# A graph-attention layer: transposed adjacency and z get two buffers each, and the aggregation of a tile is issued bank by bank between other products

## The diff under test

`z` gets one buffer per tile of the pair, so that `scale_rows` waits for the `add_x` of the same tile of the pair before. In the usual run (`run.exact` is off, one adjacency part) the transposed adjacency alternates between two of the three parts of `adjT`, its transpose waits for the aggregation two pairs back, and SyncE issues it in the step before, behind the transposes of the sums. TensorE's order becomes P1, P5, P6, P2, bank 0 of tile 0's aggregation (8 matmuls), P7, P3, bank 1 of tile 0's aggregation (8 matmuls), P4, tile 1's aggregation (both banks).

```diff
-        z = sb("z", [P, D], F32)
+        z = sb("z", [P, 2, D], F32)
...
+        def adjT_parts(run, k):
+            return slice(0, ADJ_PARTS) if run.exact else slice(k % 2, k % 2 + 1)
...
                 def turn_adj(i, k):
                     queue_ready()
                     adj_converted(run, i, k)
-                    if k >= 1:
+                    if run.exact and k >= 1:
                         sp.wait_ge(sig.agg_u_done, done(run, i, k - 1))
+                    elif k >= 2:
+                        sp.wait_ge(sig.agg_u_done, done(run, i, k - 2))
+                    turned = adjT_parts(run, k)
                     sp.dma_start_transpose(
-                        adjT[:, 0:run.parts, :, :, :].rearrange("p a t c r -> p (a t c) r"),
+                        adjT[:, turned, :, :, :].rearrange("p a t c r -> p (a t c) r"),
...
-                    if live(k - 2):
-                        turn_adj(i, k - 2)
                     if live(k - 3):
                         store(i, k - 3, 1)
...
                     if live(k + 1):
                         turn_sums(i, k + 1)
+                    if live(k - 1):
+                        turn_adj(i, k - 1)
                     if live(k + 3) and k + 3 >= 2:
...
# add_x, elu_exp, elu: z[:, :] becomes z[:, t, :]
...
                     dve.wait_ge(agg_done, done(run, i, k))
                     if t == 0:
                         dve.wait_ge(sig.factor_ready, done(run, i, k))
-                    if 2 * k + t >= 1:
-                        dve.wait_ge(sig.sum_ready, tile_done(run, i, k, t) - 1)
-                    dve.tensor_tensor(z[:, :].rearrange("p (h f) -> p h f", f=F),
+                    if k >= 1:
+                        dve.wait_ge(sig.sum_ready, tile_done(run, i, k - 1, t))
+                    dve.tensor_tensor(z[:, t, :].rearrange("p (h f) -> p h f", f=F),
...
                     multiply(t_left[:, :], A12, M2, False, sig.p2_done)
+
+                def project_second_half(i, k):
                     pe.wait_ge(sig.mixed_seeded, done(run, i, k))
                     m_ready(k, M7)
-                    multiply(u_bank, F5, M7, False, sig.p7_done)
-
-                def project_second_half(i, k):
+                    multiply(u_left[:, k % 2, :], F5, M7, False, sig.p7_done)
                     pe.wait_ge(sig.rest_turned, done(run, i, k, 32))
                     m_ready(k, M3)
                     multiply(mixed[:, :], F7, M3, False, sig.p3_done)
+
+                def project_last(i, k):
                     pe.wait_ge(sig.c22_added, done(run, i, k))
                     m_ready(k, M4)
                     multiply(u_left[:, k % 2, :], A22, M4, False, sig.p4_done)
...
-                def aggregate(i, k, t, done_sem):
-                    if t == 0:
+                def aggregate(i, k, t, halves, done_sem):
+                    if t == 0 and 0 in halves:
                         pe.wait_ge(sig.adj_turned, done(run, i, k, 16))
...
-                    if 2 * k + t >= 1:
+                    if 0 in halves and 2 * k + t >= 1:
                         pe.wait_ge(sig.z_ready, tile_done(run, i, k, t) - 1)
...
-                                for half in range(2):
+                                for half in halves:
...
-                    last.then_inc(done_sem, 1)
+                    if 1 in halves:
+                        last.then_inc(done_sem, 1)
...
                     if live(k - 2):
-                        aggregate(i, k - 2, 0, sig.agg_t_done)
+                        aggregate(i, k - 2, 0, (0,), sig.agg_t_done)
                     if live(k):
                         project_second_half(i, k)
                     if live(k - 2):
-                        aggregate(i, k - 2, 1, sig.agg_u_done)
+                        aggregate(i, k - 2, 0, (1,), sig.agg_t_done)
+                    if live(k):
+                        project_last(i, k)
+                    if live(k - 2):
+                        aggregate(i, k - 2, 1, (0, 1), sig.agg_u_done)
```

More of the change, by code:

```diff
@@ L374, in step @@
                     if k in range(LOOP_FROM, LOOP_FROM + UNROLL):
-                        for count in (done(run, i, k), done(run, i, k + 1), done(run, i, k - 3),
+                        for count in (done(run, i, k), done(run, i, k + 1), done(run, i, k - 2 if run.exact else k - 3),
                                       tile_done(run, i, k - 3, 1), tile_done(run, i, k - 2, 0),
@@ L378, in step @@
                             sp.compute_val(count)
-                        for back in (1, 2):
-                            sp.compute_val(exact_done(i, k - back, 2) if run.exact else done(run, i, k - back, 2))
-                    if live(k - 2):
-                        turn_adj(i, k - 2)
+                        sp.compute_val(exact_done(i, k - 1, 2) if run.exact else done(run, i, k - 1, 2))
                     if live(k - 3):
@@ L500, in add_x @@
                     pool.wait_ge(sig.elu_ready, tile_done(run, i, k, t))
-                    pool.tensor_tensor(x_ring[:, k % RING, t, :], x_ring[:, k % RING, t, :], z[:, :], ALU.add).then_inc(
+                    pool.tensor_tensor(x_ring[:, k % RING, t, :], x_ring[:, k % RING, t, :], z[:, t, :], ALU.add).then_inc(
                         sig.sum_ready, 1)
@@ L646, in elu_exp @@
                         act.wait_ge(sig.elu_ready, tile_done(run, i, k, t) - 1)
-                    act.activation(g[:, :], z[:, :], ACT.Relu, scale=-1.0).then_inc(sig.g_neg_ready, 1)
+                    act.activation(g[:, :], z[:, t, :], ACT.Relu, scale=-1.0).then_inc(sig.g_neg_ready, 1)
                     act.wait_ge(sig.g_neg_ready, tile_done(run, i, k, t))
@@ L937, in elu @@
                     dve.wait_ge(sig.g_exp_ready, tile_done(run, i, k, t))
-                    dve.scalar_tensor_tensor(out=z[:, :], in0=g[:, :], scalar=-1.0, in1=z[:, :], op0=ALU.add,
+                    dve.scalar_tensor_tensor(out=z[:, t, :], in0=g[:, :], scalar=-1.0, in1=z[:, t, :], op0=ALU.add,
                                              op1=ALU.max).then_inc(sig.elu_ready, 1)
@@ L1096, in aggregate @@
                             for part in range(2):
-                                for half in range(2):
-                                    last = pe.matmul(agg[:, half, :], adjT[:, adj_part, t, c, :],
+                                for half in halves:
+                                    last = pe.matmul(agg[:, half, :], adjT[:, adjT_parts(run, k).start + adj_part, t, c, :],
                                                      wh[:, k // PER_BATCH % 2, part, c, half * BANK:(half + 1) * BANK],
```

## The program it belongs to

```python
# B, N, D = 32, 512, 1024;  H, F = 16, 64
h = maximum(layernorm(x), 0)
Wh = (h @ W).reshape(B, N, H, F)                 # one 1024 x 1024 weight
e = leaky_relu(Wh1 + Wh2)                        # per row and head, from Wh and a
att = softmax(where(adj == 0, NEG_INF, e))       # e does not depend on the column
h_prime = (att * adj) @ Wh                       # so: row factor * (adj @ Wh)
return x + elu(h_prime)
```

## The kernel as it stood

| | |
|---|---|
| median of the runs | 1753.53 us |
| profiled execution, its own time | 1752.75 us |
| its span in the profile | 1750.9 us |
| TensorE (PE) busy, matmuls | 1640.2 us (94%), 7426 |
| VectorE (DVE) busy | 1539.4 us (88%) |
| ScalarE (ACT) busy | 1053.8 us (60%) |
| GpSimd (POOL) busy | 836.5 us (48%) |
| SyncE's DMA queue, share of the 16 DMA engines | 74.6% |
| granted TensorE clock, mean | 0.984 |
| VectorE idle before `scale_rows` (L931), all / released by GpSimd's `add_x` (L501) | 119.0 / 105.3 us |
| TensorE idle before aggregation matmuls (L1098), all / released by the transposed adjacency | 17.9 / 13.9 us |
| one transpose of the adjacency, issue to landing | 3.9 us |

### Its profile

One profiled execution on the slowest core, in us unless ns is written; L12 is line 12 of the kernel. 1 busy time (PEld: TensorE's weight loads), 2 busy tenths in 40 slices (PEclk: granted clock), 3 DMA queues, 4 the chain that ended last, 5 costly groups with the idle time before them and its releaser, 6 DMA issues.

```text
span 1750.9 us, 24406 instructions
## 1 busy us (share of the span) xinstructions
PE 1640.2 (94%) x7426; PEld 719.8 (41%) x7426; DVE 1539.4 (88%) x2077; ACT 1053.8 (60%) x1544; POOL 836.5 (48%) x1163
## 2 busy tenths in 40 slices
PE   2699999999999999999999999999999999999993
PEld 1244444444444444444444444444444444444441
DVE  7689999899898889989988989988989898999972
ACT  4355566666665666666656666665666666666652
POOL 1044454454455355455445445544445545554533
PEclk9899999999999999999999999999999999999997
DMA  5586777887887887888788688769778777867751
GB/s 198 115 180 150 175 172 179 197 189 174 191 197 166 181 199 167 179 196 191 173 183 189 173 196 195 168 180 197 163 184 199 186 170 199 197 163 186 175 127 68
DMA packets 593338, 309.25 MB, mean 177 GB/s; under 512 B 542864, under 2 KB 542864, under 8 KB 593040
## 3 DMA queue, kind: packets, MB, share of 16 engines
q1 hardware_dynamic: 592016, 303.11, 74.6%
q10 hardware_dynamic: 1152, 4.19, 0.6%
HBM read 105.91 MB, written 67.11 MB: 99 GB/s over the span
## 4 chain that ended last, share of the span: by engine, by line
POOL 34%; issue 32%; DVE 13%; PE 10%; SPq 3%; DMA 2%; ACT 1%; POOLq 1%; DVEq 0%; ACTq 0%
POOL x_ring L501 15%; PE u_left L1043 4%; POOL floor L459 4%; POOL rstd L438 4%; PE agg L1098 3%; POOL var_eps L430 3%; POOL den L496 2%; DVE stats L776 2%; POOL root L435 2%; PE mixed L1043 2%; SPq L355 2%; DMA hT_lo<-blocks 1%; DVE blocks L790 1%; DVE z L931 1%; SPq L350 1%
## 5 line engine op out<-in xcount | busy, mean ns | idle before, releaser
L501 POOL TENSOR_TENSOR x_ring<-x_ring,z 128x1024 f32<-128x1024 f32 x128 | 360.4, 2815 | 418.7 <-DVE z L938 418.7
L1098 PE MATMUL agg<-wh,adjT 128*128 128x512 f16 x2048 | 466.5, 381 | 17.9 <-DMA adjT<-adj_b 13.9
L1043 PE MATMUL u_left<-m_hi,hT_hi 128*128 128x512 f16 x1024 | 392.5, 383 | 39.7 <-ACT mixed L592 17.0
L1043 PE MATMUL u_left<-m_lo,hT_hi 128*128 128x512 f16 x1024 | 391.8, 383 | 0.0
L1043 PE MATMUL u_left<-m_hi,hT_lo 128*128 128x512 f16 x1024 | 391.8, 383 | 0.0
L563 ACT ACTIVATE blocks_hi<-blocks 128x1024 f16<-128x1024 f32 (+1 forms) x192 | 227.8, 1187 | 179.3 <-DVE blocks L793 179.1
L1098 PEld LDWEIGHTS agg<-wh,adjT 128*128 128x128 bf16 x2048 | 197.1, 98 | 273.5 <-DVE z L931 25.6
L801 DVE TENSOR_TENSOR blocks<-blocks,blocks_hi 128x1024 f16<-128x1024 f32 (+1 forms) x192 | 264.2, 1377 | 0.1
L647 ACT ACTIVATE g<-z 128x1024 f32<-128x1024 f32 x128 | 131.6, 1028 | 219.2 <-DVE z L931 218.9
L931 DVE TENSOR_TENSOR z<-agg,factor 128x1024 f32<-128x1024 f32 x128 | 156.1, 1220 | 119.0 <-POOL x_ring L501 105.3
L430 POOL TENSOR_TENSOR var_eps<-mv,eps_col 128x2 f32<-128x2 f32 x64 | 65.3, 1020 | 399.8 <-DVE mv L783 399.8
(11 more groups left out here) (89 smaller groups left out, 2232.1 us busy)
## 6 DMA issues: line engine op xcount, KB each, us to landing
x_ring<-in_x SPq DMA_DIRECT2D x64, 1024.0 KB, 6.0
out<-x_ring SPq DMA_DIRECT2D x128, 512.0 KB, 3.1
adj_in<-in_adj SPq DMA_DIRECT2D x64, 512.0 KB, 4.1
wh<-in_L_gnn_W ACTq DMA_DIRECT2D x8, 512.0 KB, 9.2
hT_hi<-blocks_hi SPq DMA_TRANSPOSE x192, 5.0
hT_lo<-blocks SPq DMA_TRANSPOSE x192, 4.8
x_ring<-in_L_gnn_a SPq DMA_DIRECT2D x1, 1024.0 KB, 6.9
adjT<-adj_b SPq DMA_TRANSPOSE x64, 3.9
```

Of the source, the lines that this page charges most:

```text
L501: pool.tensor_tensor(x_ring[:, k % RING, t, :], x_ring[:, k % RING, t, :], z[:, :], ALU.add).then_inc(sig.sum_ready, 1)
L1043: last = pe.matmul(bank, hT_part[:, slot, c, :], m_part[:, m, c, :], start=(start and c == 0 and hT_part is hT_hi and m_part is m_hi), sto ...
L1098: last = pe.matmul(agg[:, half, :], adjT[:, adj_part, t, c, :], wh[:, k // PER_BATCH % 2, part, c, half * BANK:(half + 1) * BANK], start=( ...
```

## Measured

New time over old: 0.9703, so faster.

The changed kernel takes 1700.97 us (median of 4 runs, 1699.39 to 1702.2) against 1753.05 us: a ratio of 0.9703, 95% interval 0.9686 to 0.972. The forecast was 1721 us, with 1705 to 1741 us as its range; the gain is 52 us where 32 us were forecast.

What follows compares the result with a forecast made beforehand. VectorE set the loop's pace at 25.63 us a step; after the change TensorE would, at 25.1 us. About 0.5 us in 62 steps, 31 us, off 1753.5 us gave about 1722 us; forecast 1721 us, range 1705 to 1741 us.

Steps and rivals of the forecast that it cites:

- The loop: In each loop step, the second z removes VectorE's 1.71 us stand; the step falls from 25.63 us to TensorE's 25.1 us.
- The two gaps of TensorE: P4 starts 0.42 us after P3's last matmul, tile 1's aggregation 0.42 us after P4's; mostly the missing 0.5 us a step.
- The sum: Over the whole kernel, about 0.5 us saved in each of 62 steps, 31 us, giving about 1722 us.
- the 13.9 us: Waits for the adjacency transpose; issuing it earlier should return some of them.
- the tail a little: At the kernel's end, a little time returned, with no size given.
- new small waits: Waits expected to take back about as much as the earlier adjacency transpose and the tail return.
- The cover for the seeding of mixed: Bank 0 of tile 0's aggregation, between P2 and P7, also covers ScalarE's seeding of `mixed`; no size given.
- The way to slower: Adjacency transpose queued first delays normalising and VectorE's sums; at 1 us over 25.1 us a step, about 1780 us; slower 0.08.
- A microsecond to spare: In the loop, VectorE's work around tile 0's and tile 1's `scale_rows` closes within 25.1 us, about a microsecond to spare.
- The 6.4 us: After tile 0's `scale_rows` (1.22 us, under P4's 2.6 us), VectorE needs about 6.4 us to tile 1's `scale_rows`, as now.

## Review

### Why the prediction was right in its mechanism and too small in its sum

**The main cause.** The one z buffer made VectorE stand still for 1.71 us in each step of the loop, until GpSimd's `add_x` had read it, and VectorE's round (its work of one step, with that stand) set the pace. The second z buffer alone took the kernel from 1753.09 to 1706.55 us, 46.5 of the 52 us; the changed kernel with one z put back measured 1752.74 us, no gain at all. So the second z is both nearly enough and indispensable.

**The loop: right.** The forecast said that the step falls from 25.63 to TensorE's 25.1 us and wins about 31 us in 62 steps. It fell to 25.04 us, and the 55 steps behind the first six won 30.7 us. Half a microsecond a step would have been 27.5 us for these 55; that they come so near to the 31 us for all 62 is chance. The two gaps of TensorE, ahead of P4 and of tile 1's aggregation, closed as forecast; the 0.42 us that the forecast gives for each run from the start of one matmul to the start of the next, of which 0.216 us is the usual distance, so that each gap was worth 0.2 us.

**The sum took one row for the whole span: wrong.** The forecast priced all steps with a row from the middle of the loop. The first five steps, from one `scale_rows` of tile 0 to the next, were not like it: they took 27.56 us before, and 26.19 us after. VectorE also searches the weights' largest value there, one reduction per step:

```profile
L768 DVE TENSOR_REDUCE w_top<-m_hi x7: 2268/2268/2274, 72.0 to 230.0; 128x1 f32<-128x2048 f16 x7
```

(The same instructions of the kernel before: count, shortest, median and longest ns, first and last start.) With 2.27 us more on VectorE, its round stays above TensorE's 25.04 us even after the change, so these steps win 1.37 us each and not 0.5. The sixth, in which VectorE catches up, took 25.58 us before and 24.28 us after. Together the six won 8.1 us, where half a microsecond each gives 3.

**The end was cancelled by a guess: wrong.** This is the term that was mis-sized most: next to nothing in the sum, 13.3 us measured. The forecast let the adjacency return "some" of the 13.9 us waited for it and "the tail a little", and set new small waits against both. No such waits of TensorE came up in the loop: between 300 and 1600 us it waited 0.2 us for the transposed sums and 4.9 us at the three turns of the hardware loop, against 6.2 us there before. And the profile before had told where the 13.9 us lay: 12.0 us of them in TensorE's last two pairs, where no product of a later pair fills the time. TensorE's timeline at the end of the kernel before:

```profile
1706.04 5.31 PE L1098 MATMUL agg<-wh,adjT 128*128 128x512 f16 x16 [3.96 <-DMA adjT<-adj_b]
1712.67 3.63 PE L1098 MATMUL agg<-wh,adjT 128*128 128x512 f16 x16 [1.32 <-DVE z L931]
1724.35 5.04 PE L1098 MATMUL agg<-wh,adjT 128*128 128x512 f16 x16 [8.05 <-DMA adjT<-adj_b]
1730.71 3.63 PE L1098 MATMUL agg<-wh,adjT 128*128 128x512 f16 x16 [1.32 <-DVE z L931]
```

And of the changed kernel:

```profile
1663.85 3.61 PE L1106 MATMUL agg<-wh,adjT 128*128 128x512 f16 x16 [1.59 <-DVE z L937]
1670.81 5.31 PE L1106 MATMUL agg<-wh,adjT 128*128 128x512 f16 x16 [3.35 <-DVE z L937]
1677.53 3.61 PE L1106 MATMUL agg<-wh,adjT 128*128 128x512 f16 x16 [1.41 <-DVE z L937]
1682.46 3.63 PE L1106 MATMUL agg<-wh,adjT 128*128 128x512 f16 x16 [1.32 <-DVE z L937]
```

The last four aggregations started within 1730.71 - 1706.04 = 24.7 us before, and within 1682.46 - 1663.85 = 18.6 us after; the waits for the transposes are gone. Behind them, the last `scale_rows` had waited for `add_x` once more:

```profile
1736.53 1.22 DVE L931 TENSOR_TENSOR z<-agg,factor 128x1024 f32<-128x1024 f32 x1 [2.20 <-POOL x_ring L501]
```

In the changed kernel it starts without a wait. The end, from tile 0's `scale_rows` of the last pair but two to the end of the span, fell from 57.4 to 44.1 us: 5.0 us ahead of the four aggregations, where the wait of 3.96 us had stood, 6.1 us among them and 2.2 us behind. It takes both parts: with one z put back into the changed kernel the end was 3.8 us shorter than before, and with the adjacency's old buffer and place put back 1.9 us.

Together, 8.1 + 30.7 + 13.3 - 1.7 = 50.4 us, the difference of the spans but for rounding. Against half a microsecond for each of these 61 steps, 30.5 us, the end gave 13.3 us more, the first six steps 5.1 us more, the other steps 3.2 us more, and the start took 1.7 us.

**The cover for the seeding of mixed: no effect that can be measured.** The forecast counted it in favour of the new order. With the old order put back, the kernel took 1702.77 us against 1700.97 us, with overlapping intervals. In the changed kernel's trace ScalarE's copy ends at 1019.08 us, 0.3 us before TensorE is through with P2 and takes the next matmul at 1019.39 us, so in that step there was nothing to cover. The kernel before did have such waits, 5.7 us in 15 steps between 400 and 1600 us; with the second z alone, in the old order, one of 0.6 us was left.

**The way to slower: harmless in the loop, but it showed at the start.** The forecast feared that the adjacency's transpose, queued ahead of the rest blocks' transposes, would delay the normalising that waits for them, and so VectorE's sums. ScalarE's wait there did grow, from 58.3 to 107.8 us in all. Between 300 and 1600 us VectorE waited for ScalarE's normalising only 2.0 us in all, in 7 steps, within what it has to spare, and TensorE did not wait for it. But shortly ahead of tile 0's first `scale_rows` the delay went through. Before, ScalarE and then VectorE:

```profile
106.84 1.24 ACT L551 ACTIVATE blocks<-x_ring,shift,rstd 128x1024 f32<-128x1024 f32 x1 [2.56 <-DMA hT_lo<-blocks]
108.17 1.22 DVE L790 TENSOR_TENSOR blocks<-blocks 128x1024 f32<-128x1024 f32 x1 [1.31 <-issue]
```

After:

```profile
108.50 1.24 ACT L557 ACTIVATE blocks<-x_ring,shift,rstd 128x1024 f32<-128x1024 f32 x1 [5.51 <-DMA hT_lo<-blocks]
109.83 1.23 DVE L796 TENSOR_TENSOR blocks<-blocks 128x1024 f32<-128x1024 f32 x1 [2.35 <-issue]
```

SyncE issued the last of these transposes at 100.80 us instead of 99.51 us, behind the adjacency's, and VectorE's sums came 1.66 us later; so did the first `scale_rows`, 118.03 us against 116.37 us. It follows VectorE's own work without a wait, while the aggregation that it reads had ended at 117.36 us; with TensorE's old order put back it stood at 118.11 us. The order would have cost nearly as much by itself: in the two runs where ScalarE went on earlier, at 105.59 us with the adjacency's old place put back and at 107.03 us with one z, `scale_rows` waited 1.96 and 1.07 us for bank 1 behind P3 and started at 117.7 us all the same. Since the transposes of the run with one z also stood behind the adjacency's and yet landed that much earlier, how much of the 1.66 us the queue explains stays open.

**A microsecond to spare: right.** The forecast gave VectorE a round of 23.9 us without its stand. With the second z alone VectorE waited 1.10 us for TensorE in a step of 25.04 us, a round of 23.94 us. In the changed kernel it waits 0.80 us, a round of 24.24 us, because one product takes longer there; the last section shows it. The 6.4 us that the forecast set from tile 0's to tile 1's `scale_rows` run from start to start, not from the end of the first; after the change they are 1009.42 - 1003.19 = 6.23 us.

**A price of the order that the forecast did not name.** The new order needs the transposed adjacency one product, 2.6 us, earlier. With the adjacency's old buffer and place put back into the changed kernel it took 1723.58 us, 17 us more than with the second z alone.

### What to carry to other kernels

A wait that one buffer forces on an engine with 88% busy time can set the pace, though a fuller engine (94%) seems to be the limit: read the period, subtract each engine's stands, and the one whose round closes is the limit. Price each stage with its own rows, the filling and the draining as well: here 12.0 us of waits stood at the end, where no later work fills them, and the end gave 13.3 us back, but only once both the z and the adjacency had their second buffer. And where several edits go in together, leave each one out in turn: here one gave nearly all, one mattered at the end, and one was not missed when it was left out, but made another necessary.

### What the runs showed of the hardware

VectorE and GpSimd held each other up, and the hold shows as a longer instruction and not as idle time. In the changed kernel VectorE's product for the scores (L860, two inputs in SBUF) starts while GpSimd's `add_x` runs, and takes 1.64 us. Above it stands `right_lo` (L854), which also reads two tensors from SBUF; below it are the statistics (L782), which read one:

```profile
1007.69 1.22 DVE L854 SCALAR_TENSOR_TENSOR wh<-right,wh 128x1024 f16<-128x1024 f32 x1
...
1010.56 1.64 DVE L860 TENSOR_TENSOR right<-right,a_sum 128x1024 f32<-128x1024 f32 x1
...
1016.48 2.46 DVE L782 BATCH_NORM_STATS2 stats<-x_ring 128x6 f32<-128x512 f32 x4
```

`add_x` of the two tiles, in the same step:

```profile
1007.86 3.26 POOL L507 TENSOR_TENSOR x_ring<-x_ring,z 128x1024 f32<-128x1024 f32 x1 [3.83 <-DVE z L944]
...
1016.54 2.36 POOL L507 TENSOR_TENSOR x_ring<-x_ring,z 128x1024 f32<-128x1024 f32 x1 [2.83 <-DVE z L944]
```

In the kernel before, where the product came after the `add_x`, it took 1.21 us:

```profile
1008.40 3.34 POOL L501 TENSOR_TENSOR x_ring<-x_ring,z 128x1024 f32<-128x1024 f32 x1 [1.85 <-DVE z L938]
```

```profile
1012.98 1.21 DVE L854 TENSOR_TENSOR right<-right,a_sum 128x1024 f32<-128x1024 f32 x1
```

The `add_x` itself took 3.26 us in the changed kernel beside `right_lo`, and 2.36 us beside the statistics. `scale_rows`, which reads one of its inputs from PSUM, took its usual 1.21 us at 1009.42 us under the same `add_x`. The Trainium skill's page "SBUF — State Buffer", section "SBUF: two separate sides", says that a VectorE instruction with two SBUF inputs and a GpSimd instruction that reads SBUF lock a shared pair of ports, and that the later one is blocked until the first is done. These rows agree with that, with some 0.4 us on VectorE's side and 0.9 us on GpSimd's.

So the removed stand came back in part: in the first steps, where VectorE alone sets the pace, tile 1's `scale_rows` came 1.79 us earlier in the step and the longer product took 0.42 us of it, which leaves the 1.37 us gained. With the second z alone, in TensorE's old order, tile 1's `scale_rows` waits for TensorE in the loop, the product there starts after the `add_x` and takes 1.22 us again, and the step is 25.04 us as well; so in the loop the hold costs nothing. In the kernel before, the 3.34 us of `add_x` were part of the stand itself: with 2.36 us, as an estimate from these two durations, the stand would have been some 0.7 us instead of 1.71 us. No run tried that.
